# A recommendation tower on one core: look-ups from tile 0 on, in eight blocks of 6, 8 or 9 tables, and another order at the end

## The chip, the cores and the metric

One NeuronCore of a Trainium2 chip runs the whole kernel; the other cores are idle. The metric is the time of one execution on the device in microseconds (us), the median of several runs. TensorE is called PE, VectorE DVE, ScalarE ACT, GpSimd POOL and SyncE SP.

## The reference

For each of 2048 samples, 26 embedding rows of 128 floats are fetched from 26 tables and joined with a dense row, which makes 27 vectors. All 351 pairwise dot products of the 27 vectors, and the dense row itself, are the input of a small MLP of 512, 256 and 1 outputs.

```
e = jnp.stack([tbl_0[ids[:, 0]], ..., tbl_25[ids[:, 25]]], axis=1)     # (2048, 26, 128)
combined = jnp.concatenate([e, r_dense_x[:, None, :]], axis=1)          # (2048, 27, 128)
interact = jnp.einsum('bfd,bgd->bfg', combined, combined)
z = interact[:, TRIU_I, TRIU_J]                                         # 351 pairs, i < j
h = jnp.concatenate([z, r_dense_x], axis=1)
h = jnp.maximum(h @ W_top1 + b_top1, 0.0)                               # 479 -> 512
h = jnp.maximum(h @ W_top2 + b_top2, 0.0)                               # 512 -> 256
y = h @ W_top3                                                          # 256 -> 1
```

Nine of the tables (numbers 0, 1, 4, 8, 9, 13, 17, 21, 23) have 1000 rows, the others between 1250 and 125000. All is float32.

## The kernel before, in words

The batch is cut into 16 **tiles** of 128 samples, t = 0 to 15. For each tile the 27 features must stand transposed (128 dimensions on the partitions) in one half of the buffer `ct`. There are three ways into it.

- A **gather**: POOL issues one indirect DMA for one table and one tile (128 rows of 512 bytes, line 408) into `rows` or `looked_up`. PE transposes up to eight such tiles into one of two PSUM buffers (`ring`, line 475), and ACT (units 0 and 2) or DVE (units 1 and 3) copies the unit into `ct` (lines 590 and 730). `t_units` lists the units, and `transposes(t, u)` waits for the gathers of a unit.
- A **look-up**: the nine small tables lie in SBUF, each split into a high and a low part (`split_high` on ACT, line 637, and `split_low` on DVE, line 719). Look-up q serves one table and 256 samples, a block of two tiles. PE spreads the 256 ids of a pair of look-ups (q even and q odd) over the partitions (`spread`, line 419); DVE compares them with row numbers, eight instructions for eight chunks of a table (`compare`, line 708), which makes a one-hot matrix; PE multiplies the table's two parts with it, 16 matmuls (lines 453 and 454); ACT reads the result (`read_table`, line 572) and puts it into `ct` (`place_table`, line 602). In the head of the kernel ACT makes two of the eight chunks (`ACT_CHUNKS`, lines 580 and 585).
- The **dense row** is copied by ACT (`place_dense`, line 609).

Then `products(t, g)` forms the dot products in four **gaps** g = 0 to 3 of 16 matmuls (line 490); ACT and DVE each copy one half of a unit into `z` (lines 595 and 726); SP stores `z` to DRAM (`store_z`, line 328) and loads it back by pairs (`load_pairs`, lines 344 and 346), and PE runs the MLP for a batch of two tiles in seven **pieces** (`mlp_piece`: pieces 0 to 3 the first layer, lines 506 and 508, pieces 4 and 5 the second, line 514, piece 6 the last, line 518), some gaps later. Batches b = 0 to 6 are two tiles each, batches 7 and 8 are tile 14 and tile 15 alone. SP stores the result (`store_y`, line 353).

The order on each engine is written out by hand. PE does, for each tile and gap: the products; in gap 3 the transposes of units 1 and 2 of the next tile; the look-ups of that gap (`gap_lookups`, from `lookups_until`); in gap 1 the transposes of unit 0 of the next tile; the MLP pieces of that gap (`gap_pieces`). DVE copies its half of `z`, in gap 3 its transposed unit, and then makes the one-hots of the gap's further look-ups and of the first look-up of the next gap. `spread` for the next pair stands in front of the matmuls of an odd look-up and waits until DVE has compared that look-up whole.

Seven blocks of nine tables, 63 look-ups, cover tiles 1 to 14, 8 of them in the head and 55 in 51 gaps; tiles 0 and 15 take all 26 tables by gathers, the others 17. That makes 290 gathers, which POOL issues in the order of the tiles. SP's order at the end is `store_y(b - 1)` after `load_pairs(b)`, for each b, and so the store of y for batch 6 stands ahead of the stores of `z` of tile 15.

Of the kernel before, what the change touches and what calls it, by code (L numbers as in the profile page):

```python
# [35 lines left out]
ACT_CHUNKS = [3, 7]  # L36
# [4 lines left out]
LOOKUPS = (TILES // 2 - 1) * NO  # L41
HEAD_LOOKUPS = 8
# [24 lines left out]
DENSE_BUFS = 3  # L67

# [5 lines left out]

def gathered_from(t):

    return 0 if t in (0, LAST) else NO
# [72 lines left out]
def by_act(q, c):  # L150

    return q < HEAD_LOOKUPS and c in ACT_CHUNKS

# [23 lines left out]
def dlrm(nc, dense_cols, ids, ids_rows, tables, w1, b1, w2, b2, w3, out):  # L177
    with ExitStack() as ctx:
# [6 lines left out]
        def sem(name):  # L185
# [20 lines left out]
        y = small[32:33, 0:BLOCK]  # L206
# [9 lines left out]
        raw = z[:].rearrange("p h c g -> p (h c g)")[:, 0:RAW_BUFS * CHUNKS * DIM].rearrange(  # L216
            "p (r n) -> p r n", r=RAW_BUFS)
# [38 lines left out]
        y_stored = sem("y_stored")  # L256
# [3 lines left out]
        def load_table(eng, k):  # L260


            src = tables[ONE_HOT[k]].rearrange("(p c) d -> p (c d)", c=CHUNKS)
            r = k % RAW_BUFS
            for a, b in ((0, WIDE), (WIDE, CROWS)):
                eng.dma_start(raw[a:b, r, :], src[a:b, :]).then_inc(raw_loaded[r], 16)
# [52 lines left out]
        def _(sp):  # L319
# [29 lines left out]
            def store_y(b):  # L349
                t, n = BATCHES[b]  # L350
                sp.wait_ge(mlp_read, PIECES * (b + 1))
                dst = out[t * P:(t + n) * P, :].rearrange("(t s g) o -> o s t g", t=n, s=SBLK)
                sp.dma_start(dst, y[:, 0:n * P].rearrange("o (s t g) -> o s t g", s=SBLK, t=n)).then_inc(y_stored, 16)
# [22 lines left out]
            for b, (t, n) in enumerate(BATCHES):  # L376
                for tile in range(t, t + n):
                    store_z(tile)
                load_pairs(b)
                if b >= 1:  # L380
                    store_y(b - 1)
            store_y(NB - 1)
            sp.wait_ge(y_stored, 16 * NB)

        @block.gpsimd
        def _(pool):
            pool.memset(ident[:], 0.0).then_inc(cleared, 1)
            pool.memset(pick[:], 0.0).then_inc(cleared, 1)
            pool.iota(row_no_i[:], [[1, CHUNKS]], base=0, channel_multiplier=CHUNKS).then_inc(consts_made, 1)
            pool.wait_ge(cleared, 2)  # L390
            pool.affine_select(out=ident[:], in_=ident[:], compare_op=ALU.not_equal, fill=1.0, base=0,
                               pattern=[[-1, P]], channel_multiplier=1).then_inc(consts_made, 1)
            pool.affine_select(out=pick[:], in_=pick[:], compare_op=ALU.not_equal, fill=1.0, base=0,
                               pattern=[[-1, NO], [0, P]], channel_multiplier=1).then_inc(consts_made, 1)
            for t in range(TILES):
                if t < 2:
                    pool.wait_ge(idx_loaded[t], 16)
                for u, (first, n) in enumerate(t_units(t)):
                    if t >= ROW_BUFS:
# [4 lines left out]
                    if t == LAST and u == 0:  # L404
                        pool.wait_ge(placed, LAST - 2)
                    for f in range(first, first + n):
                        table = FEATURES[f]
                        pool.indirect_dma_start(  # L408
                            gathered_rows(t, f), None, tables[table],
                            bass.IndirectOffsetOnAxis(ap=idx[:, t, table:table + 1], axis=0)).then_inc(  # L410
                                gathered[t % ROW_BUFS][u], 16)

        @block.tensor
        def _(pe):
            def spread_pair(bank, p):

                for q in range(2 * p, min(2 * p + 2, LOOKUPS)):
                    at = q // NO * BLOCK + P
                    mm = pe.matmul(bank[:, q % 2, :], pick[:, q % NO, :], ids16[:, at:at + BLOCK],  # L419
                                   start=True, stop=True)  # L420
                return mm

            def spread(p):

                if p >= 2:
                    pe.wait_ge(one_hot_made, dve_made_count(1 if p == 2 else 2 * p - 1, CHUNKS - 1))
                if 2 * p < LOOKUPS:
                    spread_pair(ids_bank(2 * p), p).then_inc(ids_spread, 1)
# [7 lines left out]
            def look_up(q):  # L436

                k = q % NO
                if q < NO:
                    pe.wait_ge(lo_made, q + 1)  # L440
# [91 lines left out]
            for q in range(HEAD_LOOKUPS):  # L532
                if q == 7:
                    pe.wait_ge(ids_converted, 2)
# [5 lines left out]
                if q == 6:  # L540
                    transposes(0, 2)
            transposes(0, 3)
            for t in range(TILES):
                for g in range(GAPS):
# [23 lines left out]
        def _(act):  # L568
            def read_table(q):

                act.wait_ge(one_hot_used, CHUNKS * (q + 1))
                act.copy(looked_up[:, q // NO % 2, q % NO, :], table_bank(q)).then_inc(table_read, 1)  # L572
# [39 lines left out]
            def read_piece(b, j):  # L612
# [28 lines left out]
            act.copy(ids16[:, P:P + BLOCK], ids_int[:, P:P + BLOCK]).then_inc(ids_converted, 1)  # L641
            split_high(0)
            split_high(1)
            act.wait_ge(row_no_made, 2)
            act.activation(minus_row[:], row_no[:], ACT.Copy, scale=-1.0).then_inc(minus_row_made, 1)
            act.wait_ge(minus_row_made, 1)
            for k in range(HEAD_LOOKUPS):
                if k + 2 < NO:
                    split_high(k + 2)
                if k >= 1:  # L650
                    read_table(k - 1)
                compare(k, ACT_CHUNKS[0])
                compare(k, ACT_CHUNKS[1])
                if k == 2:
                    act.copy(ids16[:, P + BLOCK:BATCH], ids_int[:, P + BLOCK:BATCH]).then_inc(ids_converted, 1)
                if k == 3:
                    read_transposed(0, 0)
                if k == HEAD_LOOKUPS - 1:
                    read_transposed(0, 2)
            place_dense(0).then_inc(placed, 1)  # L660
            read_table(HEAD_LOOKUPS - 1)
            act.wait_ge(lo_made, NO)
            act.wait_ge(weights_loaded, 16 * 6)
            for t in range(TILES):
                nxt = t + 1
                tables_of = NO if 0 < nxt < LAST else 0
                early = min(tables_of, lookups_until(GAPS * t + 2) - (nxt - 1) // 2 * NO)
                for g in range(GAPS):
                    read_products(t, g)
                    if g == 3 and t < LAST - 1:  # L670
# [6 lines left out]
                    if g == 3 and t == LAST - 1:  # L677
                        for j in range(N1 - 1):
                            read_piece(PAIRED - 1, j)
                        read_transposed(nxt, 2)  # L680
                        read_piece(PAIRED - 1, N1 - 1)
                    if g == 1 and t < LAST:
# [3 lines left out]
                        if early == tables_of:  # L686
                            mm.then_inc(placed, 1)
                    if g == 2 and t < LAST and early < tables_of:
                        for k in range(early, NO):
                            mm = place_table(nxt, k)  # L690
                        mm.then_inc(placed, 1)
            for j in range(N1, PIECES):
# [6 lines left out]
        def _(dve):  # L699
# [16 lines left out]
            def split_low(k):  # L716

                dve.wait_ge(hi_made, k + 1)
                dve.tensor_tensor(tab_lo[0:CROWS, k].rearrange("p c d -> p (c d)"), raw[0:CROWS, k % RAW_BUFS, :],
# [17 lines left out]
            for k in range(HEAD_LOOKUPS):  # L737
                for c in range(CHUNKS):
                    compare(k, c)
                    if c == ACT_CHUNKS[0]:  # L740
                        split_low(k + 1)
                if k == 5:
                    read_transposed(0, 1)
            dve.wait_ge(lo_made, NO)
            read_transposed(0, 3)
            for q in gap_lookups(0, 0)[:1]:
                compare_table(q)
            for t in range(TILES):
                for g in range(GAPS):
                    read_products(t, g)  # L750
                    if g == GAPS - 1 and t < LAST:
                        for u in range(1, len(t_units(t + 1)), 2):
                            read_transposed(t + 1, u)
                    for q in [*gap_lookups(t, g)[1:], *gap_lookups(t, g + 1)[:1]]:
                        compare_table(q)

# [24 lines left out]
```

## Time and profile before

| | |
|---|---|
| median of 3 runs | 416.82 us (416.55 to 420.32) |
| profiled execution, device time | 415.45 us |
| its span, first to last instruction | 413.6 us |
| outside the span | 1.85 us |
| PE busy | 380.2 us (92%) |
| DVE busy | 290.6 us (70%) |
| POOL busy | 280.8 us (68%) |
| ACT busy | 207.7 us (50%) |
| gathers | 290, the last issued at 368.66 us |

The span is that of the profiled execution; the time of a run is the span and the 1.85 us around it. The profiled execution was 1.37 us below the median of the timed runs. "z(t, g)" below means DVE's copy of the products of tile t, gap g; z(2, 0) starts at 92.92 us, z(14, 0) at 364.54 us and z(15, 0) at 382.83 us, and the windows in the rows below are cut at such starts.

### The profile page before, as it was taken

Reading aid. Unit: us, or ns where it says so; the run is one execution under the profiler, and the core shown is the slowest. Engines: PE = TensorE matmul, PEld = TensorE weight load, DVE = VectorE, ACT = ScalarE, POOL = GpSimd, SP = SyncE. Lnnn points to the kernel's source line nnn. Section 1 sums busy time; section 2 is a strip of 40 time slices with the busy share of each in tenths; the row PEclk is TensorE's granted clock in tenths of the full one; section 3 lists DMA queues with packets and bytes.
Section 4 is the critical chain, followed back from the end, with each engine's and each line's share of the span. In section 5 each row is a group of like instructions: output and inputs, shape, how many; then the busy total and the mean of one; then the engine's idle time right before and its main releaser. Section 6 shows DMA issues by size and latency. Waiting matters only on the chain.

```text
span 413.6 us, 7530 instructions
## 1 busy us (share of the span) xinstructions
PE 380.2 (92%) x2861; PEld 343.4 (83%) x2861; DVE 290.6 (70%) x581; ACT 207.7 (50%) x409; POOL 280.8 (68%) x299
## 2 busy tenths in 40 slices
PE   2769789889999999999999999999999999999958
PEld 1657689879989898988999899988999988988847
DVE  3987869999786878688777887688887773433300
ACT  3796517365426363633737363543626355754422
POOL 8777777777777777777777777777777777750000
PEclk9998969999999999999999999999999999999987
DMA  7993122343412423242142424225142324152020
GB/s 200 265 245 122 44 59 62 77 86 95 86 53 66 110 69 86 72 88 86 54 92 64 93 87 87 60 60 125 52 86 71 88 86 89 55 116 55 0 52 2
DMA packets 62729, 35.59 MB, mean 86 GB/s; under 512 B 51616, under 2 KB 56441, under 8 KB 62685
## 3 DMA queue, kind: packets, MB, share of 16 engines
q1 hardware_dynamic: 52694, 15.44, 17.8%
q0 software_dynamic: 9280, 19.02, 16.4%
q10 hardware_dynamic: 720, 0.66, 0.5%
q8 instruction: 23, 0.38, 0.4%
q14 instruction: 12, 0.10, 0.1%
HBM read 29.33 MB, written 5.76 MB: 85 GB/s over the span
## 4 chain that ended last, share of the span: by engine, by line
PE 78%; DVE 7%; POOL 5%; issue 4%; DMA 3%; ACT 3%; SPq 1%; POOLq 0%; DVEq 0%
PE ring L490 23%; PE table_out L453 14%; PE table_out L454 12%; PE mlp L506 10%; PE mlp L514 6%; PE ring L475 5%; DVE one_hot L708 4%; PE mlp L508 3%; POOL looked_up L408 3%; PE spread_ids L419 2%; PE mlp L518 2%; DVE z L726 2%; DMA rows<-in_tbl,idx 2%; POOL rows L408 2%; ACT z L595 1%
## 5 line engine op out<-in xcount | busy, mean ns | idle before, releaser
L408 POOL DMA_INDIRECT rows<-in_tbl,idx x272 | 259.0, 952 | 82.9 <-issue 80.8
L708 DVE TENSOR_SCALAR one_hot<-spread_ids,row_no 125x256 fp32r<-125x256 f32 x476 | 190.7, 472 | 1.4 <-PE spread_ids L419 0.9
L453 PE MATMUL table_out<-one_hot,tab_hi 125*128 125x256 f32 x472 | 125.1, 300 | 10.2 <-ACT one_hot L585 5.2
L454 PE MATMUL table_out<-one_hot,tab_lo 125*128 125x256 f32 x472 | 118.5, 286 | 0.0
L726 DVE COPY z<-ring 108x432 f32<-108x432 f32 x64 | 59.6, 932 | 79.3 <-PE ring L490 79.3
L490 PEld LDWEIGHTS ring<-ct 128*108 128x108 f32 x1024 | 106.0, 176 | 8.9 <-issue 4.6
L490 PE MATMUL ring<-ct 128*108 128x108 f32 x1024 | 109.2, 260 | 1.8 <-DVE ct L730 1.0
L453 PEld LDWEIGHTS table_out<-one_hot,tab_hi 125*128 125x128 f32 x472 | 91.0, 193 | 19.1 <-issue 6.3
L454 PEld LDWEIGHTS table_out<-one_hot,tab_lo 125*128 125x128 f32 x472 | 91.2, 193 | 0.0
L595 ACT COPY z<-ring 108x432 f32<-108x432 f32 x64 | 60.1, 940 | 52.5 <-PE ring L490 52.5
L572 ACT COPY looked_up<-table_out 128x256 f32<-128x256 f32 x59 | 22.5, 382 | 72.2 <-PE table_out L454 72.0
L506 PE MATMUL mlp<-pairs,w_sb 117*128 117x256 f32 (+1 forms) x216 | 49.6, 368 | 4.7 <-DMA pairs<-z_dram 4.7
L590 ACT COPY ct<-ring 128x1024 f32<-128x1024 f32 (+1 forms) x32 | 42.4, 1326 | 13.7 <-PE ring L475 13.7
L506 PEld LDWEIGHTS mlp<-pairs,w_sb 117*128 117x128 f32 x216 | 37.8, 201 | 8.5 <-DMA pairs<-z_dram 5.0
L475 PE MATMUL ring<-ident,rows 128*128 128x128 f32 x272 | 38.6, 278 | 2.8 <-DVE z L726 1.5
L730 DVE COPY ct<-ring 128x1024 f32<-128x1024 f32 (+1 forms) x18 | 34.4, 1913 | 8.4 <-PE ring L475 8.2
L475 PEld LDWEIGHTS ring<-ident,rows 128*128 128x128 f32 x272 | 31.6, 143 | 6.0 <-issue 5.7
L602 ACT COPY ct<-looked_up 128x128 f32<-128x128 f32 x126 | 33.9, 469 | 0.0
L616 ACT ACTIVATE h<-mlp,b_sb 128x256 f32<-128x256 f32 (+1 forms) x36 | 16.2, 450 | 32.3 <-PE mlp L508 32.3
L514 PE MATMUL mlp<-h,w_sb 128*128 128x256 f32 (+1 forms) x144 | 30.4, 357 | 0.0
L514 PEld LDWEIGHTS mlp<-h,w_sb 128*128 128x128 f32 x144 | 24.2, 190 | 2.3
L408 POOL DMA_INDIRECT looked_up<-in_tbl,idx x18 | 18.9, 1047 | 5.4 <-issue 5.1
(40 smaller groups left out, 172.4 us busy)
## 6 DMA issues: line engine op xcount, KB each, us to landing
z_dram<-z SPq DMA_DIRECT2D x64, 87.8 KB
rows<-in_tbl,idx POOLq DMA_INDIRECT x272, 2.5
z<-in_tbl SPq DMA_DIRECT2D x9, 448.0 KB
pairs<-z_dram SPq DMA_DIRECT2D x14, 117.0 KB
pairs<-z_dram SPq DMA_DIRECT2D x7, 104.0 KB
w_sb<-in_W_top SPq DMA_DIRECT2D x1, 702.0 KB
dense_t<-in_dense_cols ACTq DMA_DIRECT2D x5, 128.0 KB
w_sb<-in_W_top SPq DMA_DIRECT2D x1, 512.0 KB
```

Source lines behind the costliest of these rows:

```text
L408: pool.indirect_dma_start(gathered_rows(t, f), None, tables[table], bass.IndirectOffsetOnAxis(ap=idx[:, t, table:table + 1], axis=0)).then ...
L453: pe.matmul(table_bank(q), tab_hi[0:CROWS, k, c, :], hot, start=(c == 0), stop=False)
L454: pe.matmul(table_bank(q), tab_lo[0:CROWS, k, c, :], hot, start=False, stop=(c == CHUNKS - 1)).then_inc(one_hot_used, 1)
L475: mm = pe.transpose(ring[n % 2][:, i // 4, (i % 4) * P:(i % 4 + 1) * P], gathered_rows(t, first + i), ident[:])
L490: mm = pe.matmul(ring[n % 2][0:GCOLS, i // 4, (i % 4) * GCOLS:(i % 4 + 1) * GCOLS], four, four, start=True, stop=True)
L506: pe.matmul(acc(b, j), w1_sb[0:PCHUNK, c, m], pairs[:, b % 2, c, 0:cols], start=(c == 0), stop=False)
L514: mm = pe.matmul(acc(b, j), w2_sb[:, c, m], h1[:, c, 0:cols], start=(c == 0), stop=(c == N1 - 1))
L590: act.copy(*transposed_unit(t, u)).then_inc(ring_read_act, 1)
L595: act.copy(z_view(t, gu, 0), gram_view(t, gu, 0)).then_inc(ring_read_act, 1)
L708: dve.tensor_scalar(one_hot[:, (q * CHUNKS + c) % OH_BUFS, :], ids_bank(q)[0:CROWS, q % 2, :], row_no[0:CROWS, c:c + 1], None, ALU.is_equa ...
L726: dve.tensor_copy(z_view(t, gu, 1), gram_view(t, gu, 1)).then_inc(ring_read_dve, 1)
L730: dve.tensor_copy(*transposed_unit(t, u)).then_inc(ring_read_dve, 1)
```

## The change

- **Blocks.** The look-ups come in eight blocks of 6, 8, 9, 8, 9, 8, 9 and 9 tables, block b for tiles 2b and 2b + 1. That is 66 look-ups in place of 63. Block 0, six look-ups, is the head; blocks 1 to 7, 60 look-ups, go into gaps 0 to 54, each block into the eight gaps (block 1: seven) that end one gap ahead of its tiles. Where a block has nine tables, its first gap has two look-ups.
- **Gathers.** Tiles 0 and 1 gather 20 tables each, tiles 4, 5, 8, 9 and 12 to 15 gather 17, and tiles 2, 3, 6, 7, 10 and 11 gather 18: 284 in all.
- **Head.** In the head ACT makes two chunks of each of the first four look-ups and one of the last two, compares ahead of reading the look-up before, and places each table at once for tile 0. Tables 6 to 8 are split in tile 0 (one each in gaps 0 to 2), and the ids of blocks 2 to 7 are converted by ACT in gap 0 of tile 0. ACT waits for the weights at tile 2 and not before tile 0.
- **Staging.** The staging buffers `raw` change halves of `z`, so that half 0 is free first.
- **y stores.** There are four buffers for y. The stores for batches 0 to 5 keep their place; those for batches 6, 7 and 8 follow the last loads of pairs.
- **Tail order.** Tile 15 has three transposed units. Between the last products of tile 14 and the first of tile 15 PE does pieces 0 and 1 of batch 6, where it did pieces 0 to 3; pieces 2 and 3 follow the products of tile 15.

```
-ACT_CHUNKS = [3, 7]
-LOOKUPS = (TILES // 2 - 1) * NO
-HEAD_LOOKUPS = 8
+BLOCK_TABLES = [6, 8, 9, 8, 9, 8, 9, 9]
+BLOCK_FIRST = [sum(BLOCK_TABLES[:b]) for b in range(len(BLOCK_TABLES) + 1)]
+LOOKUPS = BLOCK_FIRST[-1]
+HEAD_LOOKUPS = BLOCK_TABLES[0]
...
+def block_of(q):
+    return max(b for b in range(len(BLOCK_TABLES)) if BLOCK_FIRST[b] <= q)
+def table_of(q):
+    return q - BLOCK_FIRST[block_of(q)]
 def gathered_from(t):
-    return 0 if t in (0, LAST) else NO
+    return BLOCK_TABLES[t // 2]
...
 def lookups_until(n):
-    gaps = GAPS * (LAST - 3) + 3
-    return min(LOOKUPS, HEAD_LOOKUPS + -(-n * (LOOKUPS - HEAD_LOOKUPS) // gaps))
+    for b in range(1, len(BLOCK_TABLES)):
+        first, end = max(0, 2 * GAPS * (b - 1) - 1), 2 * GAPS * b - 1
+        if n <= end:
+            return BLOCK_FIRST[b] + -(-(n - first) * BLOCK_TABLES[b] // (end - first))
+    return LOOKUPS
...
-    return q < HEAD_LOOKUPS and c in ACT_CHUNKS
+    return q < HEAD_LOOKUPS and c in ((3, 7) if q < 4 else (7,))
...
                 load_pairs(b)
-                if b >= 1:
+                if 1 <= b < PAIRED:
                     store_y(b - 1)
-            store_y(NB - 1)
-            sp.wait_ge(y_stored, 16 * NB)
+            for b in range(PAIRED - 1, NB):
+                store_y(b)
+            for r in range(Y_BUFS):
+                sp.wait_ge(y_stored[r], 16 * len(range(r, NB, Y_BUFS)))
...
                     if g == 3 and t == LAST - 1:
                         transposes(LAST, 1)
-                        for j in range(N1 - 1):
-                            mlp_piece(PAIRED - 1, j)
+                        mlp_piece(PAIRED - 1, 0)
                         transposes(LAST, 2)
-                        transposes(LAST, 3)
-                        mlp_piece(PAIRED - 1, N1 - 1)
-            for j in range(N1, PIECES):
+                        mlp_piece(PAIRED - 1, 1)
+            for j in range(2, PIECES):
                 mlp_piece(PAIRED - 1, j)
...
             for k in range(HEAD_LOOKUPS):
-                if k + 2 < NO:
-                    split_high(k + 2)
-                if k >= 1:
-                    read_table(k - 1)
-                compare(k, ACT_CHUNKS[0])
-                compare(k, ACT_CHUNKS[1])
+                if k + 1 < HEAD_LOOKUPS and k:
+                    split_high(k + 1)
+                for c in range(CHUNKS):
+                    if by_act(k, c):
+                        compare(k, c)
+                if k == 0:
+                    split_high(1)
+                else:
+                    read_table(k - 1)
+                    place_table(0, k - 1)
...
+                    if t == 0 and g == 0:
+                        act.copy(ids16[:, 2 * BLOCK:BATCH], ids_int[:, 2 * BLOCK:BATCH]).then_inc(ids_converted, 1)
+                    if t == 0 and HEAD_LOOKUPS + g < NO:
+                        split_high(HEAD_LOOKUPS + g)
...
+                    if t == 0 and HEAD_LOOKUPS + g < NO:
+                        split_low(HEAD_LOOKUPS + g)
```

## Rows read from the trace of the kernel before

**Rows 1.** Windows, tiles 2 to 14: length, busy per engine, clock, DMA share, GB/s.
```profile
92.92:140.92 48.00, 46.87 (x366) 43.41 (x367) 38.90 (x83) 21.68 (x46) 36.42 (x39) 1.00 0.33 80
140.92:186.59 45.67, 45.23 (x352) 41.30 (x352) 35.79 (x74) 22.47 (x47) 34.39 (x38) 1.00 0.33 80
186.59:235.01 48.42, 47.44 (x367) 43.26 (x367) 38.98 (x82) 23.16 (x49) 36.58 (x39) 1.00 0.32 79
235.01:283.88 48.87, 47.88 (x370) 43.59 (x369) 38.97 (x83) 23.15 (x49) 36.94 (x40) 1.00 0.32 78
283.88:329.54 45.66, 45.22 (x352) 41.29 (x352) 35.79 (x75) 22.44 (x48) 34.69 (x37) 1.00 0.33 81
329.54:364.54 35.00, 34.41 (x264) 30.83 (x264) 17.49 (x26) 20.52 (x42) 26.47 (x29) 1.00 0.33 80
364.54:382.83 18.29, 17.66 (x129) 15.38 (x128) 6.23 (x6) 9.91 (x12) 3.84 (x5) 1.00 0.35 78
```

**Rows 2.** Timeline of the end: start, duration, engine, line; idle before and releaser.
```profile
387.39 0.91 ACT L595 COPY z<-ring 108x432 f32<-108x432 f32 x1 [0.60 <-PE ring L490]
...
391.91 0.94 PE L506 MATMUL mlp<-pairs,w_sb 117*128 117x128 f32 x6
...
392.41 0.71 SPq L353 DMA_DIRECT2D out<-small  x1
...
393.22 3.26 SPq L328 DMA_DIRECT2D z_dram<-z  x4
...
398.47 0.26 ACT L623 COPY small<-mlp 1x128 f32<-1x128 f32 x1 [0.47 <-PE mlp L518]
...
403.13 1.65 PE L506 MATMUL mlp<-pairs,w_sb 117*128 117x128 f32 x6 [4.70 <-DMA pairs<-z_dram]
...
411.87 0.26 ACT L623 COPY small<-mlp 1x128 f32<-1x128 f32 x1 [0.47 <-PE mlp L518]
```

**Rows 3.** Windows, the last batch: columns as in the first group.
```profile
403.10:413.60 10.50, 8.56 (x52) 7.85 (x52) 0.00 (x0) 2.46 (x7) 0.00 (x0) 0.78 0.01 2
```

**Rows 4.** Timeline of the head and of tile 0, PE and ACT.
```profile
32.58 0.48 PE L475 MATMUL ring<-ident,looked_up 128*128 128x128 f32 x1 [0.26 <-DMA rows<-in_tbl,idx]
...
46.42 1.74 PE L490 MATMUL ring<-ct 128*108 128x108 f32 x16 [0.98 <-DVE ct L730]
...
48.27 0.95 ACT L595 COPY z<-ring 108x432 f32<-108x432 f32 x1 [2.11 <-PE ring L490]
...
53.13 0.60 PE L419 MATMUL spread_ids<-small,pick 9*128 9x256 f16 x2 [3.03 <-DVE one_hot L708]
```

**Rows 5.** Timeline of POOL: the 16th, the 40th and the last gather.
```profile
25.52 0.95 POOL L408 DMA_INDIRECT rows<-in_tbl,idx  x1 [0.30 <-issue]
...
56.46 0.94 POOL L408 DMA_INDIRECT rows<-in_tbl,idx  x1 [0.31 <-issue]
...
368.66 0.94 POOL L408 DMA_INDIRECT rows<-in_tbl,idx  x1 [0.30 <-issue]
```

**Rows 6.** DMA issues: the gathers, count and median us from issue to landing.
```profile
rows<-in_tbl,idx POOLq DMA_INDIRECT x272, 2.5
```

**Rows 7.** Timeline of tile 5, gap 3: DVE copy and compares, then PE's MLP piece.
```profile
180.40 2.08 DVE L730 COPY ct<-ring 128x1024 f32<-128x1024 f32 x1
182.30 3.19 DVE L708 TENSOR_SCALAR one_hot<-spread_ids,row_no 125x256 fp32r<-125x256 f32 x8
...
183.14 1.89 PE L514 MATMUL mlp<-h,w_sb 128*128 128x256 f32 x8
```

**Rows 8.** Timeline of ACT: nine tables placed; tile 14's gap 2; PE's next transposes.
```profile
64.97 2.43 ACT L602 COPY ct<-looked_up 128x128 f32<-128x128 f32 x9
...
370.12 0.97 ACT L595 COPY z<-ring 108x432 f32<-108x432 f32 x1
...
371.75 0.27 PE L475 MATMUL ring<-ident,looked_up 128*128 128x128 f32 x1
```

**Rows 9.** Group by line and shape: count, busy us, mean ns, idle before.
```profile
L719 DVE TENSOR_TENSOR tab_lo<-z,tab_hi 125x1024 fp32r<-125x1024 f32 x9 | 11.1, 1230 | 4.8 <-ACT tab_hi L637 4.8
```

More of the change, by code:

```diff
@@ L214, in dlrm @@
         idx = sb("idx", [P, TILES, TABLES], I32)
-        raw = z[:].rearrange("p h c g -> p (h c g)")[:, 0:RAW_BUFS * CHUNKS * DIM].rearrange(
-            "p (r n) -> p r n", r=RAW_BUFS)
+        raw = [z[:, int(r < 3)].rearrange("p c g -> p (c g)")[:, r % 3 * CHUNKS * DIM:(r % 3 + 1) * CHUNKS * DIM]
+               for r in range(RAW_BUFS)]
         ids_int = ct[0:NO, 1].rearrange("p g s f -> p (g s f)")[:, 0:BATCH].bitcast(I32)
@@ L255, in dlrm @@
         mlp_read = sem("mlp_read")
-        y_stored = sem("y_stored")
+        y_stored = [sem(f"y_stored{r}") for r in range(Y_BUFS)]
         block = ctx.enter_context(nc.Block())
@@ L403, in _ @@
                         pool.wait_ge(ring_filled, UNIT_NO["T", t - ROW_BUFS, old] + 1)
-                    if t == LAST and u == 0:
-                        pool.wait_ge(placed, LAST - 2)
+                    if u == 0 and first < NO and t >= 4:
+                        pool.wait_ge(placed, t - 2)
                     for f in range(first, first + n):
@@ L436, in look_up @@
             def look_up(q):
-                k = q % NO
-                if q < NO:
-                    pe.wait_ge(lo_made, q + 1)
+                k = table_of(q)
+                if q < HEAD_LOOKUPS or block_of(q) == 1 and k >= HEAD_LOOKUPS or block_of(q) == 2 and k >= BLOCK_TABLES[1]:
+                    pe.wait_ge(lo_made, k + 1)
                 if q > HEAD_LOOKUPS and q % 2:
@@ L539, in _ @@
                     transposes(0, 1)
-                if q == 6:
-                    transposes(0, 2)
-            transposes(0, 3)
+            transposes(0, 2)
             for t in range(TILES):
@@ L677, in _ @@
                     if g == 3 and t == LAST - 1:
-                        for j in range(N1 - 1):
-                            read_piece(PAIRED - 1, j)
+                        read_piece(PAIRED - 1, 0)
                         read_transposed(nxt, 2)
-                        read_piece(PAIRED - 1, N1 - 1)
+                        read_piece(PAIRED - 1, 1)
                     if g == 1 and t < LAST:
@@ L685, in _ @@
                             mm = place_table(nxt, k)
-                        if early == tables_of:
+                        if early == tables:
                             mm.then_inc(placed, 1)
-                    if g == 2 and t < LAST and early < tables_of:
-                        for k in range(early, NO):
+                    if g == 2 and t < LAST and early < tables:
+                        for k in range(early, tables):
                             mm = place_table(nxt, k)
                         mm.then_inc(placed, 1)
-            for j in range(N1, PIECES):
+            for j in range(2, PIECES):
                 read_piece(PAIRED - 1, j)
@@ L739, in _ @@
                     compare(k, c)
-                    if c == ACT_CHUNKS[0]:
+                    if c == 3 and k + 1 < HEAD_LOOKUPS:
                         split_low(k + 1)
[L742 to L745, printed above, removed]
+            read_transposed(0, 1)
+            dve.wait_ge(lo_made, HEAD_LOOKUPS)
             for q in gap_lookups(0, 0)[:1]:
```

65 lines of the change are left out of this document (37 added, 28 removed).

## The prediction

> **What bounds the kernel now.** I read the windows first, cut at the starts of DVE's copies z(t, 0). In tiles 2 to 11 the reader is to see PE busy for nearly the whole of each window, at a granted clock of 1.00, while DVE is busy for some 80% and POOL for some 75% [rows 1]. A look-up put there costs its time on PE. Next the end: SP waits with the store of y for batch 6 until 392.41 and only then, at 393.22, stores tile 15's products, whose last copies began at 387.39 and took 0.91. PE runs out of work when batch 7 is done (its last result is copied at 398.47) and starts batch 8 at 403.13, after 4.70 us of waiting for the pairs [rows 2]. It then runs at a lower mean clock, 0.78 over that window [rows 3]: 8.74 us from 403.13 to the copy at 411.87, where batch 7, with the same work, took 6.56 (391.91 to 398.47). Then the head: tile 0's products are copied first at 48.27, and PE still stands 3.03 us for DVE's one-hots at 53.13 [rows 4]. POOL last: from the 40th gather (56.46) to the 290th (368.66) it issues one each 312.2 / 250 = 1.249 us [rows 5], with a landing 2.5 us after issue [rows 6]. The last gather of tile 2 is the 60th, so at 81.4, 11.5 us ahead of z(2, 0); that of tile 14, the 264th, at 336.2, 28 us ahead of z(14, 0). POOL is early from tile 2 on, and fewer gathers give nothing there.
>
> **The tail.** With the y store out of the way SP stores tile 15 when its copies are done. From stores to the first matmul of batch 8 the chain takes 403.13 - 393.22 = 9.9 us [rows 2]. In that time PE has pieces 2 and 3 of batch 6 (eight matmuls of 256 columns each, some 1.75, as the 1.89 with the drain of the like piece at 183.14 shows [rows 7]), pieces 4 to 6 (4.6 us, from the last products, just ahead of 387.39, to 391.91) and batch 7 (6.56): 14.7 us against 9.9 and about 1 us for the last copy, so some 4 us are to spare. The wait of 4.70 goes, and with no pause ahead of it batch 8 should take batch 7's 6.56 in place of 8.74, which gives 2.18. Moving pieces 2 and 3 behind tile 15's products adds 3.5 after z(15, 0) and takes it away before. From z(15, 0) to the end: 30.8 + 3.5 - 4.7 - 2.2 = **27.4**, so -3.4. The y stores of batches 6 and 7 now wait behind the loads, and nothing but the last y store waits for them: nothing. Their cover is the four buffers.
>
> The Trainium skill, page "TensorE: Matmul & The Clock Gate", section "What's actually happening", says that an idle array falls to half rate and a busy one returns to the full rate; the two batches (8.74 against 6.56) agree with it.
>
> **Tile 14.** z(14, 0) to z(15, 0) took 18.29 [rows 1]. The two moved pieces leave (-3.5) and so do nine transposes, at about 0.11 (under the 0.13 of a look-up's matmul, below), -1.0. But tile 15 now has nine tables to place, which ACT does in gap 1, 2.43 us in a row, ahead of its copy of gap 2's products; that copy began at 370.12 and ended at 371.09, and PE's next transposes, which need its buffer, began at 371.75. The copy would end at some 373.4, and PE stands about 1.5 us, since this tile has no look-ups to cover it [rows 8]. Sum -3.0 (-4.5 if it is hidden, -2.5 if ACT also delays what follows).
>
> **Tiles 2 to 13.** These had 46 look-ups and get 50. Price: a pair of tiles with eight took 45.67, the pair 12 and 13 with three 35.0 [rows 1], so 10.67 / 5 = 2.13 each (0.13 for each of its 16 matmuls). A ninth in one gap cost more: 48.00, 48.42 and 48.87 against 45.67 are 2.3 to 3.2, as the second look-up waits for ACT's read or DVE. New per pair: (2, 3) nine to eight, -2.3; (4, 5) eight to nine, +2.7; (6, 7) nine to eight, -2.75; (10, 11) +2.7; (12, 13) three to seven, 4 x 2.13 = +8.5. In (8, 9) nine stay nine, but the double gap is gap 3, where DVE has a copy of 2.08 ahead of the compares: in a like gap the copy began at 180.40, the next eight compares 182.30 and ended 185.49, while PE had done its one look-up at 183.14 [rows 7]. Of the second pair (q = 48, 49) the odd one needs `spread`, which waits for all eight; PE would end at 185.5 + 0.4 + 1.9 = 187.8 against 182.8, so 5.0 for the second look-up where 3.2 was paid: +1.8. In (5, 3) and (11, 3) the second is even and can follow DVE chunk by chunk: 2.7 as taken. Five transposes more, 0.5. Sum **+11.2**; with every look-up at 2.13 it would be 4 x 2.13 + 0.5 = 9.0, with 3.2 for each double and stalls repeated in the gap after, 13.
>
> By the Trainium skill, page "TensorE: Matmul & The Clock Gate", section "Back-to-back issue gap", 16 matmuls of 256 columns would take 16 x 109 ns = 1.75 us, an estimate; four look-ups would be 1.5 us cheaper than by the windows. The windows hold the spread and the weight loads too, so I keep 2.13.
>
> **Head and tiles 0 and 1.** The 16th gather was issued at 25.52 and PE waited for it until 32.58 [rows 4, 5]; that stays, as tables and weights are loaded beside it. Then, estimated, eight transposes (1 us, 2 at the lower clock), the sixth look-up (2.1 less its spread, nearly twice that at the lower clock), four transposes, ACT's copy of four tables (1.1, half of the 2.08 that eight took) and 16 products (1.74 [rows 4]): z(0, 0) at 39.5 to 42, taken 40.5 in place of 48.27. The 20th gather, issued at 30.5, has landed by then. From there DVE decides: until z(2, 0) it has the compares of ten look-ups (q = 7 to 16) at 3.19 [rows 7], eight copies at 0.95 [rows 4] and two at 2.08, and the splits of tables 6 to 8 at 1.23 [rows 9]: 31.9 + 7.6 + 4.2 + 3.7 = 47.4. Its waits for `spread` and for PE after pauses add 1.5 (before, 44.65 from z(0, 0) to z(2, 0) held 40.5 of work, so 4.2 of waits): z(2, 0) at 40.5 + 47.4 + 1.5 = **89.4**, so -3.5. Bounds: the gathers allow 87.5 (the 58th is issued 18 x 1.249 after 56.46, at 78.95, lands at 81.4, and two look-ups of gap 3 and the products, 6 us, follow), -5.4; with z(0, 0) at 41.0 and all 4.2 us of waits it is 92.6, -0.3. The ids' conversion and the later wait for weights lie beside ACT's idle time: nothing. Four gathers more in tile 1 are covered: the 40th lands at 59, where DVE needs its unit at 60.
>
> **The sum.** -3.5 + 11.2 - 3.0 - 3.4 = +1.3 us of span: 414.9. With the 1.85 outside the span that is 416.8 against the profiled 415.45; the profiled execution lay 1.37 below the median, so on the scale of the runs it is 416.82 + 1.3 = 418.1.
>
> **Rivals.** First, *the head's gain is kept*: z(2, 0) is bound by the gathers (-5.4), the double gaps hide behind MLP pieces (+9.0) and ACT's tables are hidden (-4.5): -5.4 + 9.0 - 4.5 - 3.4 = -4.3, **412.5**. For it speaks that PE, not DVE, is full in tiles 2 to 13; against it, DVE's list in tiles 0 and 1, which is longer than the gathers allow. Second, on the slow side, *DVE's list eats the head*: z(2, 0) where it was (-0.3) and the doubles at their dear end (+13): -0.3 + 13 - 2.5 - 3.4 = +6.8, **423.6**. It decides from the point at which PE's pauses in tile 0 last as long as now (over 3 us, with a lower clock after them). Half of this is +4.2, the 1% mark. Third, *the order at the end does not do what it says*: tile 15's pairs still come late and batch 8 starts after a pause, giving back 6.9: **425.5**; the spare 4 us speak against it. Fourth, *the gathers rule*: each tile's start follows POOL, so six fewer give 6 x 1.249 = 7.5 at the last one, and 416.82 - 7.5 = **409.3**; the 28 us of lead at tile 14 speak against it.
>
> The Trainium skill, page "Perfetto Trace Analysis", section "Identifying the Most-Contended Engine", says to work on the engine with the highest occupancy, PE by its weight loads. Here PE gets look-ups and POOL loses gathers; by this rule the second rival is the nearer one.
>
> **How the numbers follow.** The forecast, within 1% of 416.82 (what a measurement of this kernel can tell from no change is about 1%): 0.58. First rival 0.12 and fourth 0.04: faster 0.16. Second rival, with the cases half-way to it, 0.22, third 0.04: slower 0.26. The range goes from the first rival, 412.5, to near the second, 422.5: the third and the fourth, and the dearest doubles, are left out.
>
> **What would show it.** Right: z(2, 0) near 89; the pair (12, 13) near 43.5; PE in wait for DVE at q = 15 and 49; ACT ahead of PE's transposes in tile 14; no wait ahead of batch 8, at clock 1.00, and z(15, 0) to the end 27.4. Wrong: z(2, 0) outside 87 to 93, or look-ups whose price on PE is not 2.1 to 3.2.

## The result, and the profile after

The changed kernel is slower: 422.19 us (median of 4 runs, 421.43 to 423.05) against 416.69 (413.92 to 420.32) in the same comparison, a ratio of 1.0155 with a 95% interval of 1.010 to 1.021. Its profiled execution took 421.85 us with a span of 420.0, against 413.6 before: +6.4, where I had forecast +1.3. By the medians of the runs it is +5.5, since the profiled execution before lay 1.2 below its median and the one after 0.3. The stages below are those of the profiled executions; they add up to the span.

| stage | before | forecast | after | miss |
|---|---|---|---|---|
| start to z(2, 0) | 92.92 | 89.4 | 93.59 | +4.2 |
| tiles 2 to 13 | 271.62 | 282.8 | 284.19 | +1.4 |
| tile 14 | 18.29 | 15.3 | 14.94 | -0.4 |
| z(15, 0) to the end | 30.77 | 27.4 | 27.28 | -0.1 |
| span | 413.6 | 414.9 | 420.0 | +5.1 |

The windows of the changed kernel, cut at the same starts as [rows 1] (two tiles each, then tile 14, then the end; length, PE, PEld, DVE, ACT, POOL, clock, DMA share, GB/s):

```profile
93.59:138.89 45.30, 44.26 (x349) 41.06 (x349) 35.67 (x75) 22.20 (x46) 34.33 (x37) 1.00 0.32 74
138.89:187.35 48.46, 47.47 (x368) 43.22 (x368) 38.93 (x83) 23.08 (x48) 36.58 (x40) 1.00 0.35 81
187.35:233.13 45.78, 45.35 (x352) 41.46 (x351) 35.87 (x74) 22.83 (x46) 34.50 (x38) 1.00 0.33 77
233.13:285.67 52.54, 49.43 (x371) 44.92 (x371) 39.11 (x82) 23.21 (x47) 39.74 (x43) 0.97 0.35 84
285.67:334.18 48.51, 47.52 (x368) 43.27 (x368) 38.95 (x83) 22.98 (x48) 36.62 (x40) 1.00 0.32 74
334.18:377.78 43.60, 43.08 (x333) 39.17 (x332) 29.73 (x58) 22.30 (x46) 22.55 (x24) 1.00 0.26 59
377.78:392.72 14.94, 13.19 (x104) 11.49 (x103) 5.66 (x6) 9.24 (x20) 0.00 (x0) 1.00 0.28 54
392.72:420.00 27.28, 25.16 (x188) 21.75 (x186) 3.65 (x4) 10.84 (x23) 0.00 (x0) 1.00 0.14 28
```

A pair of tiles with eight look-ups takes 45.3 to 45.8, as before; with nine, 48.5. The last pair, now seven look-ups, goes from 35.0 to 43.6. One pair stands out: tiles 8 and 9, with 52.54 at a mean clock of 0.97, and PE idle for 3.1 us of it. In tile 14 PE stands 1.36 us ahead of the transposes of tile 15, where the forecast had about 1.5:

```profile
386.53 1.06 PE L500 MATMUL ring<-ident,rows 128*128 128x128 f32 x8 [1.36 <-issue]
```

The tail did what the change says. In the timeline SP stores tile 15 (line 346) as soon as its last copy (begun at 397.28) is done, and PE begins batch 8 at 411.70 without a wait, in place of [rows 2]'s 4.70:

```profile
398.26 3.18 SPq L346 DMA_DIRECT2D z_dram<-z  x4
...
410.87 0.91 PE L543 MATMUL mlp<-h,w_sb 128*1 128x128 f32 x4
411.70 0.94 PE L531 MATMUL mlp<-pairs,w_sb 117*128 117x128 f32 x6
```

The head is where the gain is missing. PE's timeline of the head: units of tile 0 (line 500), the products (line 515), idle before and releaser in brackets:

```profile
29.22 0.39 PE L478 MATMUL table_out<-one_hot,tab_hi 125*128 125x256 f32 x1 [2.52 <-DVE one_hot L737]
...
33.21 1.97 PE L500 MATMUL ring<-ident,rows 128*128 128x128 f32 x8 [2.47 <-DMA rows<-in_tbl,idx]
34.83 0.56 PE L478 MATMUL mlp<-one_hot,tab_hi 125*128 125x256 f32 x1
...
40.58 2.88 PE L515 MATMUL ring<-ct 128*108 128x108 f32 x16 [1.45 <-issue]
```

PE waits twice, the second time 2.47 us for the 16th gather. In the kernel before it came to this gather only 0.26 us too early ([rows 4], 32.58), with look-ups to do until then. Behind the waits PE runs slowly: eight transposes take 1.97, the matmuls of the sixth look-up go on until 38.5, and the 16 products, after one more wait of 1.45, take 2.88 where [rows 4] has 1.74. The windows show the granted clock: 0.68 over the whole stretch, 1.00 again from 38 to 40.5, and 0.56 for the products (1.00 is 2.4 GHz, 0.50 the lower level, 1.2 GHz):

```profile
29.00:43.00 14.00, 9.86 (x53) 8.87 (x54) 8.96 (x19) 3.65 (x9) 10.65 (x12) 0.68 0.36 103
38.00:40.50 2.50, 1.13 (x9) 0.89 (x8) 2.39 (x7) 1.72 (x3) 1.89 (x3) 1.00 0.21 56
40.50:44.00 3.50, 3.42 (x20) 3.45 (x21) 1.34 (x4) 0.45 (x1) 2.58 (x4) 0.56 0.16 41
```

Tile 0's products are copied at 43.49, 3.0 us later than taken. Tiles 0 and 1 then last until 93.59. Their dearest gap is gap 3 of tile 1, which has two look-ups (q = 14 and 15): PE stands 2.59 us in front of the `spread` at q = 15, and the clock over the gap is 0.85:

```profile
43.49:93.59 50.10, 43.59 (x338) 41.34 (x338) 45.39 (x94) 24.33 (x42) 38.08 (x40) 0.89 0.31 74
81.97:93.59 11.62, 8.77 (x62) 8.11 (x61) 9.22 (x20) 2.31 (x5) 8.88 (x10) 0.85 0.49 113
...
88.02 0.39 PE L440 MATMUL spread_ids<-small,pick 9*128 9x256 f16 x2 [2.59 <-DVE one_hot L737]
```

### The profile page after: what moved, and what is told of

Read it like the earlier page. It is cut to its first block, busy times and chain, and to the rows that moved or that the text cites. A ratio compares the mean times of both kernels' runs of the same rounds, so it can differ in the third digit from the quotient of the medians.

```text
span 420.0 us, 7629 instructions
## 1 busy us (share of the span) xinstructions
PE 385.9 (92%) x2904; PEld 351.1 (84%) x2904; DVE 300.5 (72%) x609; ACT 205.4 (49%) x407; POOL 276.7 (66%) x293
## 4 chain that ended last, share of the span: by engine, by line
PE 72%; POOL 15%; issue 6%; DVE 4%; ACT 1%; DMA 1%; POOLq 0%
PE ring L515 20%; PE table_out L478 13%; POOL rows L429 13%; PE table_out L479 12%; PE mlp L531 10%; PE mlp L539 7%; PE ring L500 4%; PE mlp L533 3%; DVE one_hot L737 2%; DVE z L755 2%; PE spread_ids L440 2%; PE mlp L543 2%; POOL looked_up L429 2%; ACT z L614 1%; DMA rows<-in_tbl,idx 1%
## 5 line engine op out<-in xcount | busy, mean ns | idle before, releaser
L429 POOL DMA_INDIRECT rows<-in_tbl,idx x272 | 262.3, 964 | 82.9 <-issue 82.0
L737 DVE TENSOR_SCALAR one_hot<-spread_ids,row_no 125x256 fp32r<-125x256 f32 x506 | 202.4, 473 | 2.3 <-PE spread_ids L440 2.3
L478 PE MATMUL table_out<-one_hot,tab_hi 125*128 125x256 f32 x504 | 136.3, 304 | 8.0 <-DVE one_hot L737 7.2
L479 PE MATMUL table_out<-one_hot,tab_lo 125*128 125x256 f32 x504 | 129.6, 291 | 0.0
L478 PEld LDWEIGHTS table_out<-one_hot,tab_hi 125*128 125x128 f32 x504 | 99.6, 198 | 16.3 <-issue 6.6
L479 PEld LDWEIGHTS table_out<-one_hot,tab_lo 125*128 125x128 f32 x504 | 99.9, 198 | 0.0
L609 ACT COPY ct<-ring 128x1024 f32<-128x1024 f32 (+3 forms) x32 | 42.1, 1317 | 16.5 <-PE ring L500 16.5
L621 ACT COPY ct<-looked_up 128x128 f32<-128x128 f32 x132 | 37.7, 464 | 0.2
L759 DVE COPY ct<-ring 128x1024 f32<-128x1024 f32 x16 | 33.2, 2074 | 4.1 <-PE ring L500 4.1
L440 PE MATMUL spread_ids<-small,pick 9*128 9x256 f16 x64 | 12.6, 277 | 12.0 <-DVE one_hot L737 7.5
```

Source lines behind the costliest of these rows:

```text
L429: pool.indirect_dma_start(gathered_rows(t, f), None, tables[table], bass.IndirectOffsetOnAxis(ap=idx[:, t, table:table + 1], axis=0)).then ...
L478: pe.matmul(table_bank(q), tab_hi[0:CROWS, k, c, :], hot, start=(c == 0), stop=False)
L479: pe.matmul(table_bank(q), tab_lo[0:CROWS, k, c, :], hot, start=False, stop=(c == CHUNKS - 1)).then_inc(one_hot_used, 1)
L609: act.copy(*transposed_unit(t, u)).then_inc(ring_read_act, 1)
L621: return act.copy(ct_features(t, k, 1)[:, 0], looked_up[:, b % 2, k, at:at + P].rearrange("p (s g) -> p s g", s=SBLK))
L737: dve.tensor_scalar(one_hot[:, (q * CHUNKS + c) % OH_BUFS, :], ids_bank(q)[0:CROWS, q % 2, :], row_no[0:CROWS, c:c + 1], None, ALU.is_equa ...
```

## The experiments

Each of the eight kernels was timed against the kernel before; "span" is that of its profiled execution, to be held against 413.6 (before) and 420.0 (changed). There is one profiled execution of each. With the head left as in the change (the changed kernel and experiments 3, 4, 5, 7 and 8) z(0, 0) came between 42.48 and 44.86, and where tiles 0 and 1 were left too (all of these but 3 and 8), z(2, 0) came between 92.55 and 94.71: smaller differences there are not read.

**1. The y stores alone, in the kernel before.** The edit, which also brings the four y buffers that it needs (not shown):

```
...
                 load_pairs(b)
-                if b >= 1:
+                if 1 <= b < PAIRED:
                     store_y(b - 1)
-            store_y(NB - 1)
+            for b in range(PAIRED - 1, NB):
+                store_y(b)
```

> The kernel before with one part of the change alone: four y buffers, and the stores of y for batches 6, 7 and 8 behind the last loads of pairs. Theory A (the stages add up): PE's wait of 4.70 us ahead of batch 8 goes, and batch 8 takes 6.56 in place of 8.74 us, so the span falls by 6.9 from 413.6 to 406.7 and the median by the same. Rival: the pairs of tile 15 would have come late anyway, or the time returns elsewhere, and the span stays within 1 us of 413.6.

Measured: 409.01 us, ratio 0.984 (0.981 to 0.987); span 406.1. The last window is 23.89 us where it was 30.77, so 6.9 less, and the other stages moved by 1.2 us at most (z(2, 0) at 91.73). Batch 8 starts at 397.74, 9.99 us behind the stores (387.75), and PE, which ends batch 7 just then, does not wait; in [rows 2] the way from the stores to the pairs took 9.9, so there is next to nothing to spare here:

```profile
363.92:382.21 18.29, 17.66 (x129) 15.38 (x128) 6.23 (x7) 9.90 (x13) 6.22 (x7) 1.00 0.39 87
382.21:406.10 23.89, 21.70 (x172) 18.72 (x170) 3.65 (x4) 9.91 (x21) 0.00 (x0) 1.00 0.13 23
```

This one part is worth all that was expected of it, without the new order of the MLP.

**2. Unit 1 of tile 0 transposed behind the sixth look-up, in the changed kernel.**

```
                 look_up(q)
...
-                if q == 4:
-                    transposes(0, 1)
+            transposes(0, 1)
             transposes(0, 2)
```

> The changed kernel with one move: in the head PE transposes unit 1 of tile 0 after the sixth look-up and not after the fifth, so that it does not stand in wait for the 16th gather with work at hand. Theory A (PE's wait for that gather and the lower clock after it hold back tile 0): z(0, 0) falls from 43.5 to 38 to 40, z(2, 0) from 93.6 to 89 to 91, and the span from 420.0 to 415.5 to 417.5. Rival C (DVE's list of compares and splits alone sets tiles 0 and 1): z(0, 0) falls, but z(2, 0) stays within 1 us of 93.6, and so does the span, 420.

Measured: 419.12 us, ratio 1.0075 (1.005 to 1.010); span 416.0. The sixth look-up now fills the wait, and the clock holds in the head (1.00); the products take 1.74 again. Over tiles 0 and 1 it is 0.90, as without the edit (0.89). The windows of the head and of tiles 0 and 1, and the products:

```profile
29.00:39.90 10.90, 7.93 (x56) 6.57 (x57) 8.83 (x20) 3.92 (x9) 8.23 (x9) 1.00 0.49 142
39.90:91.19 51.29, 42.81 (x338) 40.06 (x338) 45.16 (x94) 24.39 (x42) 38.73 (x41) 0.90 0.30 75
...
38.12 1.74 PE L515 MATMUL ring<-ct 128*108 128x108 f32 x16 [1.22 <-ACT ct L608]
```

z(0, 0) comes at 39.90, 3.6 earlier: within what had been forecast for the change itself. Of this 2.4 are left at z(2, 0), 91.19. The rest meets the gathers of tile 2, for which PE now stands:

```profile
79.92 1.82 PE L500 MATMUL ring<-ident,rows 128*128 128x128 f32 x8 [2.25 <-DMA rows<-in_tbl,idx]
82.82 0.69 PE L500 MATMUL ring<-ident,rows 128*128 128x128 f32 x2 [1.08 <-DMA rows<-in_tbl,idx]
```

Another 1.6 us of the span come from tiles 8 and 9, at 50.94 here, which the edit does not touch (see the last section); without them the span would be 417.6 and not within the 415.5 to 417.5 expected. So the wait and the clock after it were the head's miss, and rival C, DVE's list alone, is out; but z(2, 0) is a little later than the 89 to 91 expected. Experiment 6 has the same order and z(0, 0) at 39.21.

**3. The double gap at the end of its block.** A block of nine has two look-ups in one gap.

```
-            return BLOCK_FIRST[b] + -(-(n - first) * BLOCK_TABLES[b] // (end - first))
+            return BLOCK_FIRST[b] + (n - first) * BLOCK_TABLES[b] // (end - first)
```

> The changed kernel with its look-ups counted downwards in a block, so that a block of nine has its two look-ups in the last of its eight gaps (gap 2 of an odd tile) and not in the first (gap 3). Theory A (in gap 3 DVE's copy of a transposed unit stands ahead of the second look-up's compares, and PE waits for it, at a lower clock afterwards): z(2, 0) 4 to 6 us earlier, tiles 2 and 3 some 2.5 longer, tiles 8 and 9 3 to 4 shorter than 52.5, span 414 to 416. Rival: a second look-up costs the same 2.1 to 3.2 us in any gap, and the span stays within 1 us of 420.0.

Measured: 422.59 us, ratio 1.018 (1.012 to 1.023); span 419.4. z(2, 0) came 4.9 earlier (88.71) and tiles 2 and 3 took 3.3 more, as expected. But the double of the block for tiles 8 and 9 moved to gap 2 of tile 7, and there, with no transposed unit for DVE, it cost as much as ever:

```profile
137.29:183.03 45.74, 45.31 (x353) 41.36 (x353) 35.81 (x74) 22.68 (x46) 34.62 (x37) 1.00 0.32 81
183.03:234.59 51.56, 48.96 (x368) 44.54 (x368) 39.05 (x83) 23.14 (x48) 38.90 (x42) 0.97 0.31 77
234.59:280.37 45.78, 45.35 (x352) 41.48 (x351) 35.87 (x75) 22.86 (x47) 34.76 (x37) 1.00 0.33 81
280.37:329.32 48.95, 47.96 (x371) 43.68 (x370) 38.97 (x83) 23.20 (x48) 36.81 (x40) 1.00 0.32 78
329.32:377.19 47.87, 45.19 (x349) 40.98 (x349) 32.73 (x67) 22.71 (x48) 25.46 (x27) 1.00 0.25 60
```

Tiles 6 and 7 take 51.56 (5.8 over a pair of eight), tiles 10 and 11 only 48.95. The first has q = 38 and 39 in one gap, the second 55 and 56. So theory A as I first put it, that DVE's copy in gap 3 is the price, fell; what differs is which of the two is odd. In the dear gap PE stands in front of the `spread` at the odd one (line 440). The other doubles go the same way: q = 64 and 65, in gap 2 of tile 13, are dear, with a wait of 2.16 at q = 65 though no further pair is left to spread, and tiles 12 and 13 take 47.87; in front of q = 22 and 56, the even ones, PE stands 0.55. It is the wait for the whole look-up that costs:

```profile
220.60 0.39 PE L440 MATMUL spread_ids<-small,pick 9*128 9x256 f16 x2 [2.16 <-DVE one_hot L737]
...
366.79 0.39 PE L478 MATMUL table_out<-one_hot,tab_hi 125*128 125x256 f32 x1 [2.16 <-DVE one_hot L737]
```

From this came theory D, tried in experiment 8.

**4. Six tables in the last block.** As many look-ups (63) and gathers (290) as before the change; the six gathers more are those of tiles 14 and 15.

```
-BLOCK_TABLES = [6, 8, 9, 8, 9, 8, 9, 9]
+BLOCK_TABLES = [6, 8, 9, 8, 9, 8, 9, 6]
```

> The changed kernel with six tables in the last block in place of nine: 63 look-ups and 290 gathers, as many of both as before the change. Theory A (a look-up in the gaps costs PE 2.1 us and a gather costs nothing while POOL leads): three look-ups less, 6.4 us, less six transposes, 0.6, and a shorter row of placed tables ahead of tile 15: tiles 12 and 13 take 37 to 38 us in place of 43.6 and the span falls to 413.5 to 414.5. Rival B (the gathers rule): six gathers more make the span 7.5 us longer, 427.

Measured: 414.0 us, ratio 0.995 (0.992 to 0.999); span 412.1, so 7.9 less than the changed kernel, 1 us of it from the head, which the edit does not touch, and 1.4 below the range expected. The windows from tile 10 on, two pairs, tile 14 and the end:

```profile
284.66:330.42 45.76, 45.33 (x353) 41.38 (x353) 35.80 (x75) 22.60 (x47) 34.63 (x37) 1.00 0.30 73
330.42:370.18 39.76, 38.90 (x301) 35.44 (x301) 23.54 (x42) 21.27 (x41) 30.18 (x32) 1.00 0.31 77
370.18:384.75 14.57, 13.52 (x107) 11.82 (x106) 5.66 (x6) 9.32 (x17) 0.04 (x1) 1.00 0.32 64
384.75:412.10 27.35, 25.16 (x188) 21.76 (x186) 3.66 (x4) 10.83 (x23) 0.00 (x0) 1.00 0.14 28
```

Tiles 10 and 11 lost one look-up (48.51 to 45.76), tiles 12 and 13 two (43.60 to 39.76): 6.6 us for three, 2.2 each. I had put all three into tiles 12 and 13. The last gather was issued at 369.27, and nobody waited for it: six gathers more at the end cost nothing. The gathers rule is out for the span as a whole; the early gathers are another matter (experiments 2 and 6).

**5. Tile 15's tables placed one gap later.**

```
-                    early = min(tables, lookups_until(GAPS * t + 2) - BLOCK_FIRST[nxt // 2])
+                    early = min(tables, lookups_until(GAPS * t + 2) - BLOCK_FIRST[nxt // 2]) if nxt < LAST else 0
```

> The changed kernel with one move on ACT: the nine tables of tile 15 are placed in gap 2 of tile 14, behind ACT's copy of that gap's products, and not in gap 1 ahead of it. Theory A: PE's wait of some 1.4 us ahead of tile 15's transposes goes, z(14, 0) to z(15, 0) takes 13.5 in place of 14.94 us, and the span falls from 420.0 to 418.6. Rival: the tables are then late for tile 15's products, and nothing is gained or 1 us is lost.

Measured: 418.96 us, ratio 1.007 (1.003 to 1.011); span 417.5. Tile 14 takes 13.38 where the changed kernel took 14.94, so the wait behind ACT's row of tables was worth 1.6 us, where 1.4 had been expected. The other 0.9 is tiles 8 and 9, 1.6 shorter at 50.95, and a z(2, 0) that came 0.6 later, at 94.22.

```profile
376.84:390.22 13.38, 12.99 (x104) 11.44 (x103) 5.64 (x5) 9.31 (x19) 0.00 (x0) 1.00 0.26 53
```

**6. What the first four point to, together.** The edits of experiments 2, 5 and 8 (not shown again here), and fewer nines.

```
...
-BLOCK_TABLES = [6, 8, 9, 8, 9, 8, 9, 9]
+BLOCK_TABLES = [6, 8, 8, 8, 8, 8, 8, 9]
```

> A version that should beat both: the changed kernel with unit 1 of tile 0 transposed behind the sixth look-up, the tables of tile 15 placed one gap later, the spread behind the matmuls of an odd look-up that is the second of its gap, and blocks of 6, 8, 8, 8, 8, 8, 8 and 9 tables (63 look-ups, 290 gathers). Theory D, stage by stage: z(2, 0) at 88 to 90, pairs of tiles with eight look-ups 45.3 to 45.8 each, tiles 10 and 11 with nine 48.5, tiles 12 and 13 43.6, tile 14 13.5 and the end 27.3: span 402 to 405. Rival B (the gathers set the pace once PE is faster): 290 gathers are issued until 370, PE waits for them ahead of tile 15, and the span stays above 406.

Measured: 408.52 us, ratio 0.979 (0.971 to 0.988); span 407.4, more than theory D's 402 to 405. z(2, 0) is at 86.66, after waits of 1.80 and 1.55 us for the gathers of tile 2. Tiles 2 and 3 take 49.5 with eight look-ups, 3.7 too many, since in tile 2 PE runs into the gathers of tile 3 (1.75 and 1.43) and the clock falls (0.93). From tile 4 on the stages are as expected but for the double (49.52, not 48.5), and at tile 15 no one waits for a gather, so rival B had the place wrong: the gathers set the pace early, not late. The windows of tile 2, tile 3 and tiles 4 and 5, and the first of the waits in tile 2:

```profile
86.66:112.06 25.40, 22.16 (x167) 20.45 (x167) 17.92 (x38) 10.68 (x22) 19.31 (x21) 0.93 0.36 84
112.06:136.14 24.08, 23.86 (x183) 22.12 (x182) 17.92 (x37) 11.75 (x23) 18.08 (x20) 1.00 0.33 73
136.14:181.98 45.84, 45.41 (x353) 41.52 (x353) 35.86 (x74) 22.88 (x45) 34.77 (x37) 1.00 0.35 81
...
102.61 1.09 PE L503 MATMUL ring<-ident,rows 128*128 128x128 f32 x8 [1.75 <-DMA rows<-in_tbl,idx]
```

It beats both kernels. Against experiment 1 (409.01, ratio 0.984) the intervals overlap: all of these edits together are not shown to be better than the one move of the y stores.

**7. The old order of the y stores, in the changed kernel.**

```
-                if 1 <= b < PAIRED:
+                if b >= 1:
                     store_y(b - 1)
-            for b in range(PAIRED - 1, NB):
-                store_y(b)
+            store_y(NB - 1)
```

> The changed kernel with the old order of the y stores on SP: the store for batch b - 1 behind the loads of batch b, so that batch 6's stands again ahead of tile 15's stores of z. The four y buffers and the new order of the MLP stay. Theory A: tile 15 is stored only after batch 6's last piece, 7 to 8 us later than now, PE waits 4 to 5 us ahead of batch 8 and runs it at the lower clock: span 426 to 427.5. Rival: the pieces of batch 6 that now follow tile 15's products cover it, 420 to 422.

Measured: 428.47 us, ratio 1.025 (1.017 to 1.032); span 427.7. The end is 33.91 us long where it was 27.28: 6.6 us, with the wait back in its place (the store of y, line 371, at 406.83, then the stores of z, line 346, and PE behind them). The other 1.1 us stand ahead of z(2, 0), at 94.71, and no edit touched that stage.

```profile
393.79:427.70 33.91, 26.68 (x188) 23.20 (x186) 3.65 (x4) 10.83 (x23) 0.00 (x0) 0.95 0.11 22
...
406.83 0.71 SPq L371 DMA_DIRECT2D out<-small  x1
407.64 3.60 SPq L346 DMA_DIRECT2D z_dram<-z  x4
...
417.91 1.65 PE L530 MATMUL mlp<-pairs,w_sb 117*128 117x128 f32 x6 [5.05 <-DMA pairs<-z_dram]
```

**8. The spread behind the matmuls, where an odd look-up is the second of its gap.**

```
...
-                if q > HEAD_LOOKUPS and q % 2:
+                if q > HEAD_LOOKUPS and q % 2 and not second:
                     spread((q + 1) // 2)
...
+                if q > HEAD_LOOKUPS and q % 2 and second:
+                    spread((q + 1) // 2)
```

> The changed kernel with one edit: for an odd look-up that is the second of its gap (q = 7, 15 and 49) PE spreads the next pair's ids behind its matmuls and not ahead of them, so that the matmuls can follow DVE's compares chunk by chunk. Theory D (what makes such a gap dear is the wait of the spread for the whole look-up, and the lower clock after it, not DVE's copy in gap 3): z(2, 0) 3 to 5 us earlier than 93.6, tiles 8 and 9 48.5 to 49.5 in place of 52.5, span 412.5 to 414.5. Theory A as first put (DVE's copy ahead of the compares is the price): PE still waits for DVE, only chunk by chunk, and each of these gaps gets less than 1 us shorter, span 418 or more.

Measured: 416.95 us, ratio 0.999 (0.996 to 1.001); span 416.7. Tiles 8 and 9 take 49.46, as theory D has it: 3.1 us less than in the changed kernel, and 1.5 less than in the executions whose clock held there without this edit (50.94, last section). Its rival (less than 1 us) is out there. In front of q = 49 PE stands 0.55 us and not 2.68; about 1 us over a cheap double (48.5) is left, and the runs do not tell what it is.

```profile
232.89:282.35 49.46, 48.48 (x371) 43.88 (x371) 39.10 (x82) 23.23 (x47) 37.49 (x40) 1.00 0.35 82
...
275.93 0.36 PE L479 MATMUL table_out<-one_hot,tab_hi 125*128 125x256 f32 x1 [0.55 <-ACT looked_up L594]
...
50.15 3.23 DVE L740 TENSOR_SCALAR one_hot<-spread_ids,row_no 125x256 fp32r<-125x256 f32 x8 [2.12 <-PE spread_ids L440]
```

But z(2, 0) is at 93.38, not 3 to 5 us earlier. From z(1, 3) on 1.6 us are gained (10.06 in place of 11.62), and tile 0 loses 0.8 of it: with the spread behind the matmuls DVE's next compares start later (at 50.15, the last row, it had stood 2.12 us for the spread; in the changed kernel 0.50), which costs where DVE is the fuller engine. The head, which this edit does not touch, came 0.6 later and within its scatter. The span missed its 412.5 to 414.5 by 2.2, but this was the longest of ten executions: their spans go from 414.1 to 416.7, with a median of 415.1.

## Why the prediction was wrong

Not +1.3 but +6.4 of span came, at the far end of the range, and it came as the second rival had it, nearly term by term (-0.3 + 13 - 2.5 - 3.4 = +6.8 there; +0.7 + 12.6 - 3.4 - 3.5 here). By my own signs it was wrong too: z(2, 0) lies outside 87 to 93, and the second look-up of tile 9's gap 3 (q = 49) cost PE far more than 3.2: tiles 8 and 9 took 6.8 more than a pair of eight. By steps:

- *The tail* (-3.4) was right: -3.5, alone -6.9 with the order of the MLP left as it was (experiment 1), +6.6 when undone (experiment 7). The last wait was the store of y in SP's queue, and nothing was late behind it.
- *Tile 14* (-3.0) was right: -3.35; the wait behind ACT's tables, taken at 1.5, was worth 1.6 (experiment 5).
- *Tiles 2 to 13* (+11.2): +12.6. The pairs came at -2.7, +2.8, -2.6, +3.7, +2.9 and +8.6, against -2.3, +2.7, -2.75, +1.8, +2.7 and +8.5. Only tiles 8 and 9 were off, by 1.9: I had the odd second look-up at 5.0, and that was its price where the clock held (50.94 in experiment 2, 5.2 over a pair of eight); here the clock fell after the wait. Its cause was half wrong in my mind: I put it on DVE's copy and on the spread, and experiments 3 and 8 leave all but about 1 us on the wait of the spread.
- *Head and tiles 0 and 1* (-3.5) is the step that failed: +0.7. The wait was where I had it; what it costs was not. **"z(0, 0) at 39.5 to 42, taken 40.5"** measured 43.49, beyond even the slow end. The wait for the 16th gather ended 0.6 later (33.21; I had 32.58). Behind it the transposes and the look-up ran at the lower clock until 37.6, the case of my slow end, where 40.5 lies nearer to the fast one; and the products, which I had at the full clock in both ends (1.74), took 2.88. In all six executions with this order of the head they took 2.69 to 3.19, and z(0, 0) was at 42.48 or later; in experiments 2 and 6, without the wait, they took 1.74, and z(0, 0) was at 39.90 and 39.21. Then came tiles 0 and 1: 50.1 us for the 48.9 forecast, in which two errors partly cancel, by luck. DVE was busy for 45.4 us (47.4 by my list, in which instructions that overlap are added up) and stood for 4.7, about as long as before (4.8), where I had 1.5: of the ends that I gave, 92.6 was the nearer one. Part of this waiting is the double gap of tile 1, 11.62 us at a clock of 0.85: with the spread moved it took 10.06 at 1.00 (experiment 8).

Smaller slips change nothing of this. The 48.27 that I took for z(0, 0) before is ACT's copy; DVE's begins at 49.11, and 43.8 us, not 44.65, lie between z(0, 0) and z(2, 0). The third rival comes to 418.1 + 6.9 = 425.0, not 425.5. And +4.2 is not half of +6.8 but about half-way from the forecast to it.

So the change pays 12.6 us of PE for four look-ups more in tiles 2 to 13 and a dearer double gap, gets 6.8 back in tile 14 and behind tile 15, and nothing from a head that is 5.6 us shorter at z(0, 0) and 0.7 longer at z(2, 0). What it gets back is no more than the kernel before gets from the order of the y stores alone (6.9, experiment 1). The six gathers saved at tiles 14 and 15 against experiment 4 were worth nothing. The Trainium skill, page "Perfetto Trace Analysis", section "Identifying the Most-Contended Engine", has the engine with the highest occupancy worked on first; this case agrees, with 2.2 us for each look-up taken off PE and none for six gathers more.

Not tried: the splits of tables 6 to 8 outside tile 0, so how much of DVE's list in tiles 0 and 1 they decide is only by the sum. Nor were ACT's new order in the head and the change of staging halves tried by themselves.

## What to carry to other kernels

Work that is moved from a leading queue (here POOL's gathers) to the engine that is full paid its whole price there: 2.2 us for each look-up that experiment 4 took out of the gaps, and 5 to 7 where PE then stood in wait for DVE. Look at what stands behind a command that waits in an engine's written order: on SP one small store of y held back the stores of z by 4.9 us (10.4 from z(15, 0) to the stores before, 5.5 in experiment 1) and cost 6.9, and moving it, with four buffers for y, cost nothing that the profile shows (experiment 1). A forecast that brings PE to a wait earlier should give that wait a price of its own, and what follows it two prices, one for each clock level that the rows show: here the products took 1.74 or up to 3.19.

## What the runs showed of the hardware that was not expected

The same wait had two prices. Ahead of q = 49 PE stood 2.68 us in the changed kernel and in experiment 2 alike; in the first the matmuls 1.5 us behind it went from 0.12 to 0.21 us apart and tiles 8 and 9 took 52.54 at a clock of 0.97, in the second they took 50.94 at 1.00 (the wait in the changed kernel, and the window of experiment 2):

```profile
278.29 0.39 PE L440 MATMUL spread_ids<-small,pick 9*128 9x256 f16 x2 [2.68 <-DVE one_hot L737]
...
230.73:281.67 50.94, 47.83 (x371) 43.62 (x371) 39.10 (x82) 23.24 (x47) 38.46 (x41) 1.00 0.34 84
```

Experiments 4 and 7 had 52.56 and 52.55, experiment 5 had 50.95: 1.6 us between executions that no edit near tile 9 explains. What decides it was not tried.
